# Attention in pairs of heads with float32r halves, one power for two norms, layernorm inside the chunk loop

## The chip, the cores and the metric

The program runs on one core of a Trainium2 chip, as one launch. The metric is the device time of that core in microseconds (us), the median of several runs. The engines are named as the profile names them: PE multiplies matrices (PEld is its weight load), DVE, ACT and POOL work on 128 partitions elementwise, SP issues most of the DMAs, and each follows its own list of instructions. They meet only at semaphores.

## The reference

Two sequences of 1024 tokens with 128 features go through four blocks, each behind a layernorm and with a residual:

```
x = x + attention(layernorm(x), wq, wk, wv)
x = x + experts(layernorm(x), router_w, W1, b1, W2, b2)
x = x + state_space(layernorm(x), norm_w, in_proj_w, conv_w, ...)
x = x + experts(layernorm(x), router_w, W1, b1, W2, b2)
```

The attention has 16 heads of 8 features, with rotary positions on q and k, `scores = q k^T / sqrt(8)`, a softmax over all 1024 keys and the product with v. The experts take the best of 8 per token, with a capacity of 320 tokens each; what does not fit goes to expert 0, and each is a 128-512-128 relu network. The state space starts with an RMS norm of its own input (which is a layernorm), projects to a gate, 512 channels and 4 step widths, convolves over 4 tokens, and runs a decaying recurrence over the tokens:

```
u = rmsnorm(x, norm_w);  z, xBC, dt = split(u @ in_proj_w.T)
xBC = silu(conv(xBC) + conv_b);  dt = softplus(dt + dt_bias)
y = scan(x * dt, dt * A, B, C) + D * x
return res + rmsnorm(y * silu(z), gnorm_w) @ out_proj_w.T
```

## The kernel before

Everything is fp32 unless said. Tokens lie on partitions, in 16 tiles of 128 (8 per sequence). The program is raw: each engine's order is written out by hand, and a helper such as `past` makes it wait for a semaphore's count.

**Attention.** A unit is a head of a sequence; there are 32. q and k are cut into three 16-bit parts each, and the nine products of parts are summed in one matmul: 72 rows, filled up to 96. The parts go from SBUF to DRAM (`qparts_dram`, `kparts_dram`, L463) and SP's `load` (L447, L449) reads them back into `qa` and `ka` in the layout of the matmul. A unit has 8 tiles of queries and is worked in two passes. In the first, `max_scores` (L1299, two matmuls of 512 columns per tile) fills one of two pairs of banks, `mbank`, and DVE's `maxima` (L737) takes the negative maximum of a row. POOL cuts the maxima into three parts (L564 to L572), PE transposes them (L1306), ACT copies them (L1107), and SP writes them as three more rows of `qa` (L455), so that the second product, `scores` (L1313, 99 rows), has the maximum taken off already. In this pass the keys are on partitions: 16 blocks of 128 x 512 per unit, in two banks `ebank`, and ACT takes the exponential of each (L1097). `values_product` (L1326) multiplies with the values, as four column tiles of 32 in one bank. Every two units the result is copied (L1114), transposed (L1336), summed and divided (L746, L748, L577), and at the end of a sequence added to x (L754).

The loop `groups` has 8 rounds of 4 units, the middle six as a hardware loop. The maxima run two units ahead of the exponentials. After the first round SP issues all loads for later stages in one piece (`later_loads`), with the clearing of the experts' sorted rows in DRAM (L420, L422) among them.

**State space.** At its entry DVE adds the experts' rows (L878) and takes statistics; POOL takes `var ** -0.5` (L537) for the layernorm; from that DVE works out the RMS scale, POOL takes a second power (L537, `rms`), DVE writes `xn` (L947) and ACT scales it into `un` (L1171; `un` shares its space with `gate`), which PE transposes (L1262) and projects (L1505 the step widths, L1514 the rest). DVE does softplus (L916 to L931) and then the convolution (L959). A loop over 16 chunks of 128 tokens follows, with PE, DVE, ACT and POOL each at a stage of a different chunk; its last step per chunk adds to x (L1027). Only behind that loop comes the layernorm of the second experts (L689, L692, L537, L700), 8 tiles at a time, and then transposes and the router (L1382).

**End.** After the last experts DVE adds their rows (L878), and ACT issues one DMA of 1 MB (L1247).

## Time and profile before

| what | us |
| --- | --- |
| runs | 902.6, 902.84, 903.88 (median 902.84) |
| span of the profiled execution | 905.2 |
| last exp of the attention starts | 507.90 |
| state space: first addition of expert rows | 628.15 |
| last addition of the chunk loop | 780.19 |
| output DMA issued | 899.67 |
| busy: PE, DVE, ACT, POOL | 723.8, 586.7, 427.4, 231.2 |

The profile is one execution with a clock reading at each instruction. In rows of the timeline the first number is the start in the span, the second the time from the first to the last end of the instructions that the row joins (their count is the `x` at the end of the shape), then engine, line, operation, `written<-read` and shapes; the bracket is how long the engine had been idle and what ended that. `x2` of an fp32 matmul can be one matmul in two records.

### The profile page before, as it was taken

The numbers are of one execution on the slowest core, as the hardware profiler recorded it, in microseconds if no ns is written. First come the engines' busy times: TensorE is split into PE (matmuls) and PEld (weight loads), VectorE is DVE, ScalarE is ACT, GpSimd is POOL, SyncE is SP. The second block draws the span as 40 slices with busy tenths as digits, with TensorE's granted clock in tenths as the row PEclk, the third lists the DMA queues.
The fourth block names the chain that finished last, engine by engine and source line by source line (L and its number), as shares of the span: only waits on it lengthen the run. The fifth ranks groups of instructions, "written<-read, shape, count | busy, mean of one in ns | idle before, by whom it ended". The sixth has DMA issues, their size and how long they took to land.

```text
span 905.2 us, 13763 instructions
## 1 busy us (share of the span) xinstructions
PE 723.8 (80%) x4299; PEld 349.2 (39%) x4299; DVE 586.7 (65%) x1082; ACT 427.4 (47%) x816; POOL 231.2 (26%) x386
## 2 busy tenths in 40 slices
PE   4749990599999999999998598894567789589891
PEld 2402220132333223333322146673214679446671
DVE  5667771377877778777785379233486877689331
ACT  1614770377777777677776442111474542132110
POOL 3820110011101111011111006144413456315252
PEclk9857996699999999999999999997688989899996
DMA  3230169110101111110100001302000000001303
GB/s 108 70 110 18 46 109 76 34 51 26 44 21 39 37 38 33 33 36 26 50 15 24 0 2 56 90 30 68 1 1 0 1 1 2 1 4 57 92 30 109
DMA packets 47539, 35.93 MB, mean 40 GB/s; under 512 B 11452, under 2 KB 38632, under 8 KB 47496
## 3 DMA queue, kind: packets, MB, share of 16 engines
q1 hardware_dynamic: 43064, 29.92, 13.4%
q0 software_dynamic: 2368, 4.41, 1.5%
q10 hardware_dynamic: 2064, 1.05, 0.4%
q8 instruction: 24, 0.39, 0.2%
q14 instruction: 19, 0.16, 0.1%
HBM read 22.17 MB, written 13.01 MB: 39 GB/s over the span
## 4 chain that ended last, share of the span: by engine, by line
PE 37%; DVE 22%; issue 16%; POOL 9%; SPq 6%; ACT 4%; DMA 4%; POOLq 1%; DVEq 0%; ACTq 0%
PE obank L1326 10%; PE ebank L1313 8%; PE mbank L1299 7%; POOL y_dram L626 4%; DVE before L846 4%; DVE xbc L959 4%; DVE negmax L737 4%; DVE before L844 2%; ACT probs L1097 2%; DVE stats L689 1%; PE mbank L1465 1%; DVE xn L700 1%; PE mbank L1545 1%; SPq L424 1%; SPq L420 1%
## 5 line engine op out<-in xcount | busy, mean ns | idle before, releaser
L737 DVE TENSOR_REDUCE negmax<-mbank 128x1 f32<-128x1024 f32 x256 | 302.0, 1217 | 125.0 <-PE mbank L1299 121.7
L1097 ACT ACTIVATE probs<-ebank 128x512 f32<-128x512 f32 x512 | 279.5, 595 | 154.9 <-PE ebank L1313 154.8
L1313 PE MATMUL ebank<-qa,ka 99*128 99x512 bf16 x512 | 163.1, 390 | 39.6 <-DMA qa<-maxrows 30.2
L1299 PE MATMUL mbank<-ka,qa 96*128 96x512 bf16 x512 | 141.7, 398 | 18.3 <-DMA ka<-kparts_dram 13.0
L1326 PE MATMUL obank<-probs,vstage 128*32 128x512 f32 x1024 | 138.1, 611 | 7.8 <-POOL vstage L595 6.3
L1313 PEld LDWEIGHTS ebank<-qa,ka 99*128 99x128 bf16 x512 | 41.8, 97 | 195.4 <-ACT probs L1097 147.6
L1299 PEld LDWEIGHTS mbank<-ka,qa 96*128 96x128 bf16 x512 | 48.3, 99 | 85.5 <-DVE negmax L737 21.6
L564 POOL TENSOR_TENSOR maxparts<-negmax,zeros 128x8 bf16<-128x8 f32 x32 | 6.4, 200 | 273.9 <-DVE negmax L737 273.9
L615 POOL DMA_INDIRECT sorted_dram<-xn,slot x32 | 40.3, 1260 | 67.8 <-DVE slot L831 60.4
L626 POOL DMA_INDIRECT y_dram<-y_sb,dest x42 | 39.4, 939 | 62.5 <-DVE y_sb L908 53.3
L1122 ACT ACTIVATE hidden<-mbank,b1T 128x320 f32<-128x320 f32 x28 | 14.8, 528 | 76.5 <-PE mbank L1465 76.5
L959 DVE SCALAR_TENSOR_TENSOR xbc<-before_conv,conv_w,xbc 128x512 f32<-128x512 f32 x48 | 42.0, 887 | 5.6 <-ACT xbc L1194 4.5
L577 POOL TENSOR_TENSOR att<-osum,orec 128x128 f32 (+1 forms) x16 | 7.6, 472 | 126.8 <-DVE orec L748 126.8
L1326 PEld LDWEIGHTS obank<-probs,vstage 128*32 128x32 f32 x1024 | 20.6, 108 | 49.1 <-issue 38.2
L846 DVE TENSOR_SCALAR before<-prow,r 128x512 bf16<-128x512 f32 x96 | 39.2, 480 | 0.0
L1514 PE MATMUL mbank<-xnT,winT 128*128 128x512 f32 x48 | 29.4, 720 | 9.2 <-ACT before_conv L1186 6.4
L1465 PE MATMUL mbank<-sortedT,w 128*128 128x320 f32 x112 | 35.0, 461 | 0.0
L1407 PE MATMUL obank<-w,hidden 128*128 128x128 f32 x256 | 33.5, 281 | 1.8 <-DVE y_sb L901 1.8
L1432 PEld LDWEIGHTS mbank<-onehot,before 128*128 128x128 bf16 x512 | 21.4, 96 | 28.2 <-DVE before L846 10.7
L1432 PE MATMUL mbank<-onehot,before 128*128 128x8 bf16 x512 | 25.0, 167 | 7.8 <-DVE before L844 4.6
L1407 PEld LDWEIGHTS obank<-w,hidden 128*128 128x128 f32 x256 | 30.1, 191 | 2.1 <-issue 2.1
L1122 ACT ACTIVATE hidden<-ebank,b1T 128x512 f32<-128x512 f32 x16 | 11.0, 687 | 35.1 <-PE ebank L1397 35.1
(223 smaller groups left out, 957.7 us busy)
## 6 DMA issues: line engine op xcount, KB each, us to landing
qa<-qparts_dram SPq DMA_DIRECT2D x96, 48.0 KB
ka<-kparts_dram SPq DMA_DIRECT2D x32, 144.0 KB
w<-in_L_ffn_W_dram SPq DMA_DIRECT2D x16, 256.0 KB, 2.6
sorted_dram<-zeros SPq DMA_DIRECT2D x2, 1120.0 KB, 18.5
y_dram<-y_sb SPq DMA_DIRECT2D x8, 256.0 KB, 2.6
gathered<-y_dram SPq DMA_DIRECT2D x8, 256.0 KB, 3.7
sorted_x<-sorted_dram SPq DMA_DIRECT2D x14, 129.0 KB, 2.3
qparts_dram<-parts SPq DMA_DIRECT2D x6, 256.0 KB, 3.1
```

Of the source, the lines that this page charges most:

```text
L615: pool.indirect_dma_start(sorted_dram[f][:, :], bass.IndirectOffsetOnAxis(ap=slot[:, i:i + 1], axis=0), xn[:, i, :], None).then_inc(s_scat ...
L626: pool.indirect_dma_start(y_dram[f][:, :], bass.IndirectOffsetOnAxis(ap=dest[0:n, e, m:m + 1], axis=0), y_sb[0:n, yi % 2, m, :], None).the ...
L737: dve.tensor_reduce(negmax[:, j % 2, i:i + 1], mbank[:, i % 2, :], AX.X, ALU.max, negate=True).then_inc(s_mx, 1)
L846: ins = dve.tensor_scalar(before[:, n % RANK_RING, :], columns, pj, None, ALU.is_lt if g < j // 4 else ALU.is_le)
L959: ins = dve.scalar_tensor_tensor(conv_out(u), before_conv[:, c, b, h * HALF + w:h * HALF + w + HALF], conv_w[:, c, w:w + 1], conv_out(u), ...
L1097: act.activation(probs[:, (i // 2) % 4, (i % 2) * HALF:(i % 2 + 1) * HALF], bank[4 + i % 2], ACT.Exp, scale=ATT_SCALE).then_inc(s_pr, 1)
L1299: ins = pe.matmul(bank[2 * (i % 2) + h], qa[0:KROWS, slot, i * P:(i + 1) * P], ka[0:KROWS, slot, h * HALF:(h + 1) * HALF], start=True, sto ...
L1313: pe.matmul(bank[4 + i % 2], ka[0:KROWS + PARTS, slot, (i // 2) * P:(i // 2 + 1) * P], qa[0:KROWS + PARTS, slot, (i % 2) * HALF:(i % 2 + 1 ...
L1326: ins = pe.matmul(bank[6][q:q + VCOL, :], vstage[:, vslot, 2 * k + e, :], probs[:, (2 * k + e) % 4, h * HALF:(h + 1) * HALF], start=(k == ...
L1407: ins = pe.matmul(bank[6][:, (i % 4) * D:(i % 4 + 1) * D], hidden[:, g % 2, c, (i % 4) * P:(i % 4 + 1) * P], w2[:, 0, c, :], start=(c == 0 ...
L1432: ins = pe.matmul(bank[g][:, i * EXPERTS:(i + 1) * EXPERTS], before[:, n % RANK_RING, i * P:(i + 1) * P], onehot[:, j, :], start=(j == 0 a ...
L1465: pe.matmul(bank[i][:, 0:CAP], w1[:, e, i * P:(i + 1) * P], sortedT[:, (e - 1) * CAP:e * CAP], start=True, stop=True).then_inc(s_h, 1)
```

## The change

**Attention.** q and k are now two halves: `hi` is ACT's copy into the type float32r, `lo` what DVE (for the second sequence POOL) finds left. Four products of halves make 32 rows (`PROD`), with up to two rows for the maxima and a fill to 64 (`EXP_K`); the first pass uses 33 (`MAX_K`). `unit_rows` copies the rows inside SBUF, with no DRAM between. The two heads of a pair sit at partitions 0 and 64 (`SIDE`) of `qs` and `ks`:

```diff
+        def unit_rows(eng, p, u):
+            slot, b, h = p % QK_RING, p // (PAIRS // 2), (2 * p + u) % HEADS
+            cols, rows, top = slice(b * SEQ, (b + 1) * SEQ), slice(h * HD, (h + 1) * HD), SIDE * u
+            for c in range(2):
+                eng.dma_start(qs[top + c * 2 * HD:top + (c + 1) * 2 * HD, slot, :].bitcast(F32),
+                              halves[rows, 0, :, cols].bitcast(F32)).then_inc(s_load[slot], 16)
...
+            def max_scores(m):
...
+                past(pe, s_mdone, item - 1)
+                for u in range(2):
+                    k = slice(SIDE * u, SIDE * u + MAX_K)
+                    ins = pe.matmul(mbank[:, item % 2, u * HALF:(u + 1) * HALF], qs[k, slot, i * P:(i + 1) * P],
+                                    ks[k, slot, h * HALF:(h + 1) * HALF], start=True, stop=True)
+                ins.then_inc(s_mfill, 1)
...
+            def scores(e):
...
+                past(pe, *bank_free(item))
+                k = slice(SIDE * u, SIDE * u + EXP_K)
+                pe.matmul(bank_of(item), ks[k, slot, i * P:(i + 1) * P], qs[k, slot, h * HALF:(h + 1) * HALF],
+                          start=True, stop=True).then_inc(s_efill, 1)
```

There are 16 pairs of 8 steps. A step has four blocks of scores (two per head), two or three fills of maxima (each both heads, one tile of queries, half of the keys) and the values product of the step before. Twenty fills come ahead of step 0, among them PE's values and the second sequence's projections (`first_fill`, through the exp banks), whose rope is POOL's now (`rope_all`). The exponentials use three banks, and five once the fills are through (`bank_of`). One DVE reduce takes a fill's two rows of maxima, so their number and size stay; per pair come a minimum of halves (`both_halves`), and a reciprocal and two products (`out_of`) in place of sums, and POOL adds each pair to x (`residual`). Everything is unrolled:

```diff
+        def fills_by(s):
+            return min(LEAD + 2 * s, FIRST_LEAD + 3 * s, FILLS)
...
+            for s in range(ATT_STEPS + OUT_STEP - BT + 1):
...
+                    scores(4 * s)
+                    scores(4 * s + 1)
+                fills = range(fills_by(s), fills_by(s + 1))
+                for m in fills[0:1]:
+                    max_scores(m)
+                if s < ATT_STEPS:
+                    scores(4 * s + 2)
+                for m in fills[1:]:
+                    max_scores(m)
+                if s < ATT_STEPS:
+                    scores(4 * s + 3)
+                if 1 <= s <= ATT_STEPS:
+                    values_product(s - 1)
```

PE inside the attention loop, before: two units' work in turn, scores (L1313) of one, maxima (L1299) of a later one, values (L1326).

```order
L1313 MATMUL ebank<-qa,ka 128x512 x2
L1326 MATMUL obank<-probs,vstage 32x512 x4
L1313 MATMUL ebank<-qa,ka 128x512 x2
L1299 MATMUL mbank<-ka,qa 128x512 x4
L1313 MATMUL ebank<-qa,ka 128x512 x2
L1326 MATMUL obank<-probs,vstage 32x512 x4
```

PE at the same place after: L1486 are scores, L1463 maxima (one fill is a row x2), L1500 values; `tbank` is the third exp bank.

```order
L1486 MATMUL tbank<-qs,ks 128x512
L1486 MATMUL ebank<-qs,ks 128x512
L1463 MATMUL mbank<-ks,qs 128x512 x2
L1486 MATMUL ebank<-qs,ks 128x512
L1463 MATMUL mbank<-ks,qs 128x512 x2
L1486 MATMUL tbank<-qs,ks 128x512
L1500 MATMUL obank<-probs,values 32x512 x4
```

The four score matmuls and four maximum matmuls per four values tiles are the same in number; the fills now stand one at a time between the scores.

**Loads.** SP's loads for later stages are spread over the pairs. SP before, at the end of the first round: all of them between one unit's rows of maxima (L455) and the next unit's parts (behind fifteen more loads).

```order
L455 DMA qa<-maxrows 1x8x128 x3
L410 DMA router<-in_L_ffn_router_w_dram 8x128
L411 DMA b1rows<-in_L_ffn_b_dram 32x128
L412 DMA b<-in_L_ffn_b_dram 128x1024
L414 DMA left<-in_left_dram 128x8
L415 DMA own_row<-in_own_row_dram 128x16
L416 DMA tri_tiny<-in_tri_tiny_dram 128x896
L420 DMA sorted_dram<-zeros 2240x1x128
L422 DMA sorted_dram<-in_spare_row_dram 2240x1
L420 DMA sorted_dram<-zeros 2240x1x128
L422 DMA sorted_dram<-in_spare_row_dram 2240x1
L424 DMA win_rows<-in_L_attn_b_in_proj_w_dram 128x6x128
```

SP after, around the tenth and eleventh pair: L532 are rows of maxima, L448 to L452 the halves of a pair three ahead, L480 and L485 the cleared rows.

```order
L532 DMA qs<-maxrows 2x8x128 x2
L448 DMA qs<-halves 16x1x1024 x2
L450 DMA ks<-halves 16x1x1024
L452 DMA ks<-halves 16x1x1024
L448 DMA qs<-halves 16x1x1024 x2
L450 DMA ks<-halves 16x1x1024
L452 DMA ks<-halves 16x1x1024
L480 DMA sorted_dram<-zeros 2240x1x128
L485 DMA sorted_dram<-in_spare_row_dram 2240x1
L532 DMA qs<-maxrows 2x8x128 x2
```

Each pair's rows now stand ahead of one small batch, and the clearing is in two batches.

**Entry of the state space.** The layernorm's scale and the combined scale of layernorm and RMS norm are both powers of the variance alone, so POOL takes one power for each; the combined one comes first. DVE writes 12 tiles of `un` straight from x, ACT the last four, and DVE writes `xn`, which only the residual needs, after them. Two projections go ahead of the step widths on PE, and DVE convolves one block ahead of softplus and one inside it.

```diff
+                    dve.tensor_scalar(norms[:, 0, tl], meanvar[:, tl, 1], EPS, None, ALU.add)
+                    dve.tensor_scalar(norms[:, 1, tl], meanvar[:, tl, 1], 1.0 + EPS, EPS * EPS, ALU.mult, ALU.add).then_inc(s_ln, 1)
```

**Chunk loop.** The layernorm of the second experts is done tile by tile: per chunk, DVE also does the statistics of the tile five chunks back, and the later steps of tiles further back, and POOL one power. The transposes behind the loop wait tile by tile (`m_tile`), in the order 0, 2, 1, 3, and so does the router.

```diff
+                    if 5 <= i:
+                        tile_stats(i - 5)
+                    if 6 <= i:
+                        tile_moments(i - 6)
+                    if 7 <= i:
+                        tile_variance(i - 7)
+                    if 9 <= i:
+                        tile_normalised(i - 9)
```

DVE before, in one chunk late in the loop: L1027 adds to x, L1019 sums, L990 to L1014 are other chunks' stages.

```order
L1014 TENSOR_TENSOR yg<-y_dx,gate 128x256
L1027 SCALAR_TENSOR_TENSOR x<-tbank,ysum,x 128x128
L1019 TENSOR_SCALAR ysum<-obank 128x1
L990 TENSOR_TENSOR y_before<-mbank,grown 128x256
L973 TENSOR_TENSOR cb<-mbank,upto 128x128
L977 TENSOR_TENSOR xd<-mbank,dt 128x256
```

DVE after, in the same chunk: L1114 adds to x, L1120 to L1135 are the layernorm's four steps.

```order
L1101 TENSOR_TENSOR yg<-y_dx,gate 128x256
L1114 SCALAR_TENSOR_TENSOR x<-tbank,ysum,x 128x128
L1106 TENSOR_SCALAR ysum<-obank 128x1
L1120 BN_STATS stats<-x 128x6
L1125 BN_AGGR meanvar<-stats 128x2
L1130 TENSOR_SCALAR rstd<-meanvar 128x1
L1135 TENSOR_SCALAR xn<-x,meanvar,rstd 128x128
L1077 TENSOR_TENSOR y_before<-mbank,grown 128x256
L1060 TENSOR_TENSOR cb<-mbank,upto 128x128
L1064 TENSOR_TENSOR xd<-mbank,dt 128x256
```

Four instructions now stand between the sum and the products that PE waits for.

**Output.** Each quarter of x leaves as soon as it is added:

```diff
-            act.wait_ge(s_x, 1)
-            act.dma_start(out.rearrange("b (t p) d -> p (b t) d", p=P), x[:]).then_inc(s_out, 16)
+            for g in range(4):
+                tiles = slice(4 * g, 4 * g + 4)
+                act.wait_ge(s_x, g + 1)
+                act.dma_start(out.rearrange("b (t p) d -> p (b t) d", p=P)[:, tiles, :], x[:, tiles, :]).then_inc(s_out, 16)
```

## Rows read from the trace of the kernel before

**Rows 1.** Stretches: from:to, length, busy us of PE, PEld, DVE, ACT, POOL, clock, DMA

```profile
251.20:301.30 50.10, 48.24 (x269) 15.23 (x269) 38.92 (x39) 36.26 (x70) 6.06 (x26) 1.00 0.10 34
482.00:486.00 4.00, 2.00 (x12) 0.67 (x14) 3.93 (x16) 1.40 (x3) 0.00 (x0) 1.00 0.29 70
```

**Rows 2.** Groups by line: busy us, mean ns of one, idle us before and its releasers

```profile
L737 DVE TENSOR_REDUCE negmax<-mbank 128x1 f32<-128x1024 f32 x256 | 302.0, 1217 | 125.0 <-PE mbank L1299 121.7 <-POOL maxrest L566 2.4 <-POOL maxparts L568 0.9
L1097 ACT ACTIVATE probs<-ebank 128x512 f32<-128x512 f32 x512 | 279.5, 595 | 154.9 <-PE ebank L1313 154.8
L1313 PE MATMUL ebank<-qa,ka 99*128 99x512 bf16 x512 | 163.1, 390 | 39.6 <-DMA qa<-maxrows 30.2 <-ACT probs L1097 8.8
...
L1313 PEld LDWEIGHTS ebank<-qa,ka 99*128 99x128 bf16 x512 | 41.8, 97 | 195.4 <-ACT probs L1097 147.6 <-issue 36.9
...
L1407 PEld LDWEIGHTS obank<-w,hidden 128*128 128x128 f32 x256 | 30.1, 191 | 2.1 <-issue 2.1
...
L748 DVE RECIPROCAL orec<-osum 128x16 f32<-128x16 f32 x16 | 4.1, 254 | 0.5
```

**Rows 3.** Timeline of PE within one unit of the steady loop

```profile
262.17 0.60 PE L1313 MATMUL ebank<-qa,ka 99*128 99x512 bf16 x2
...
262.61 1.03 PE L1299 MATMUL mbank<-ka,qa 96*128 96x512 bf16 x4
...
264.26 1.06 PE L1326 MATMUL obank<-probs,vstage 128*32 128x512 f32 x8
...
265.26 0.60 PE L1313 MATMUL ebank<-qa,ka 99*128 99x512 bf16 x2
```

**Rows 4.** Timeline of the start, up to the first exponentials

```profile
16.62 3.97 DVE L700 TENSOR_SCALAR xn<-x,meanvar,rstd 128x128 f32<-128x128 f32 x8 [1.75 <-POOL rstd L537]
16.88 1.02 PE L1284 MATMUL mbank<-xnT,wT 128*128 128x512 f32 x2
...
17.73 1.02 PE L1285 MATMUL mbank<-xnT,wT 128*128 128x512 f32 x2
...
52.09 1.86 PE L1299 MATMUL mbank<-ka,qa 96*128 96x512 bf16 x4 [12.96 <-DMA ka<-kparts_dram]
...
53.15 9.42 DVE L737 TENSOR_REDUCE negmax<-mbank 128x1 f32<-128x1024 f32 x8 [5.52 <-PE mbank L1299]
...
73.99 1.09 ACT L1097 ACTIVATE probs<-ebank 128x512 f32<-128x512 f32 x2 [9.32 <-PE ebank L1313]
```

**Rows 5.** Timeline of SP's queue where the loads for later stages stand

```profile
130.29 7.59 SPq L420 DMA_DIRECT2D sorted_dram<-zeros  x1
```

**Rows 6.** Timeline of the attention's end

```profile
505.01 2.16 ACT L1097 ACTIVATE probs<-ebank 128x512 f32<-128x512 f32 x4 [0.72 <-PE ebank L1313]
...
507.90 1.09 ACT L1097 ACTIVATE probs<-ebank 128x512 f32<-128x512 f32 x2 [0.72 <-PE ebank L1313]
...
512.86 1.23 DVE L754 TENSOR_TENSOR x<-x,att 128x1024 f32<-128x1024 f32 x1 [0.53 <-POOL att L577]
```

**Rows 7.** Timeline of the state space's entry

```profile
637.59 3.24 POOL L537 TENSOR_TENSOR rms<-rms,neghalf 128x8 f32<-128x8 f32 x2
...
642.81 1.12 PE L1262 MATMUL obank<-ident,gate 128*128 128x128 f32 x4 [22.44 <-ACT gate L1171]
...
652.95 0.23 DVE L916 TENSOR_TENSOR sp_tmp<-ebank,dt_bias 128x64 f32<-128x64 f32 x1 [10.54 <-PE ebank L1521]
```

**Rows 8.** Timeline of the chunk loop's last rounds and of what follows it

```profile
770.36 0.29 DVE L973 TENSOR_TENSOR cb<-mbank,upto 128x128 f32<-128x128 f32 x1 [0.71 <-PE mbank L1549]
...
785.44 4.19 DVE L700 TENSOR_SCALAR xn<-x,meanvar,rstd 128x128 f32<-128x128 f32 x16
...
791.58 2.63 PE L1382 MATMUL ebank<-xnT,routerT 128*32 128x512 f32 x8
```

**Rows 9.** DMA issues: count, KB each, median us from issue to landing

```profile
y_dram<-y_sb SPq DMA_DIRECT2D x8, 256.0 KB, 2.6
...
out_dram<-x ACTq DMA_DIRECT2D x1, 1024.0 KB, 5.1
```

More of the change, by code:

```diff
@@ L605, in _, with rope_sum @@
-            groups(pool, body)
-            weigh(PAIRS - 1)
+            pool.memset(values_flat[:, UNITS * BT * UCOL:], 0.0)
+            pool.memset(values[:, :, :, HD], 1.0).then_inc(s_pool, 1)
+            def rope_sum(n):
+                pool.wait_ge(s_projc, n)
+                pool.tensor_tensor(rope_a[:, n % RING, :], rope_a[:, n % RING, :], rope_b[:, n % RING, :], ALU.add).then_inc(s_rs, 1)
+            for n in range(1, 5):
+                rope_sum(n)
+            rsqrt(0, rstd, [1])
@@ new lines, in _ @@
+            for m in range(FIRST_LEAD):
+                maximum(m)
+            for s in range(ATT_STEPS + OUT_STEP - BT + 1):
+                if s >= OUT_STEP and (s - OUT_STEP) % BT == 0:
+                    out_of((s - OUT_STEP) // BT)
+                for m in range(fills_by(s), fills_by(s + 1)):
+                    maximum(m)
+                if 2 * s + LEAD + 2 == FILLS:
+                    both_halves(PAIRS - 1)
+                if s == ATT_STEPS - 10 and stage >= 1:
+                    dve.wait_ge(s_res, PAIRS // 2)
+                    layernorm(0, 1)
+                if s == ATT_STEPS - 8 and stage >= 1:
+                    normalise(0, 1)
@@ L919, in softplus @@
                 dve.scalar_tensor_tensor(q, v, -1.0, v, ALU.mult, ALU.min).then_inc(m_dt, 1)
+            def softplus():
+                v, e, z, z2, p, q = (sp_tmp[:, i, :] for i in range(6))
                 dve.wait_ge(m_de, 1)
@@ L1367, in _ @@
-            pe.wait_ge(s_ones, 1)
-            groups(pe, body)
-            values_product(UNITS - 1, 1, 3)
-            out_transpose(PAIRS - 1, UNITS)
+            transpose_tiles(0, xn, range(0, 2))
+            for n in range(1, 5):
+                side, h = (n - 1) // 2, (n - 1) % 2
+                pe.wait_ge(s_trc, h + 1)
+                past(pe, s_projc, n - 2)
+                rhs = xnT[:, h * HALF:(h + 1) * HALF]
+                pe.matmul(bank[(2 * n) % 4], wT[:, side, :], rhs, start=True, stop=True)
+                pe.matmul(bank[(2 * n + 1) % 4], wT[:, 3 + side, :], rhs, start=True, stop=True).then_inc(s_proj, 1)
```

834 lines of the change are left out of this document (449 added, 385 removed).

## The prediction

> **What bounds the kernel now.** The page's span is 905.2 us, 2.4 above the runs' median of 902.84; the sum below is made against the span and 2.4 is taken off at the end. The attention ends near 509, so more than half of the span is one loop. The first view is the table by stretches. A steady group of four heads takes 50.10 us, of which PE is busy 48.24, DVE 38.92 and ACT 36.26, at a granted clock of 1.00 [rows 1]: PE is the bound there. A head has 16 blocks of scores, so four of them, which I call a step, cost 50.10 / 16 = 3.13 us. The second view is the groups by line: 256 reduces on DVE of 1217 ns and 512 exps on ACT of 595 ns wait mostly for PE, and PE's scores wait 30.2 us for the rows of maxima that SP brings [rows 2]. The third is PE's timeline, read from start to start: a pair of score matmuls takes 262.61 - 262.17 = 0.44 (0.22 each, as 16-bit parts), and four column tiles of the values product, in fp32, take 265.26 - 264.26 = 1.00 [rows 3]. Four maximum matmuls run from 262.61 to about 263.5, again 0.22 each. So 8 x 0.22 = 1.76, the values (1.00) and the transpose and hand-overs (0.37) make the 3.13.
>
> **Attention, the step.** The changed step has the same blocks: four scores, two fills of maxima with two matmuls each, four values tiles. The two heads of a pair sit at partitions 0 and 64 with at most 64 rows each, where a head took 96 to 99 before, and the operands are float32r.
>
> DVE: two reduces over 1024 elements. Back to back the old ones take 9.42 / 8 = 1.18 [rows 4], so 2.36. Every eight steps a reciprocal, two products of 128x64 and a minimum of 128x16 come on top. The reciprocal is 0.25 [rows 2]; at that price for each the four are 1.0, at that of the 128x1024 residual, 1.23 [rows 6], they would be 4.9. They have 16 to 64 columns, so I take 1.0, or 0.12 a step. DVE: 2.48.
>
> ACT: four exps, back to back 2.16 / 4 = 0.54 [rows 6], and every eight steps two small copies, at most an exp each: 2.16 + 0.14 = 2.30.
>
> PE: what the trace of before doesn't show is the price of a float32r matmul of 64 rows, and whether one at partition 0 runs beside one at partition 64. The low end is a pair at the price of one 16-bit matmul: 4 x 0.22 + 1.00 + 0.07 = 1.95. One after the other it is 8 x 0.22 + 1.07 + 0.3 = 3.13, as now. The high end is the fp32 matmul of 512 columns, 17.73 - 16.88 = 0.85 [rows 4]. I take the low end, with half of the scores alone (a single bank comes free): about 2.2. The weight load of a 4-byte operand is 191 ns, of a 16-bit one 97 [rows 2]; both are under 0.22 and hidden if they overlap the matmul before. A less busy PE need not lose its clock: at 482 it is busy 2.00 of 4.00 us at 1.00 [rows 1].
>
> The Trainium skill, "TensorE: Matmul & The Clock Gate", Part 3, The mechanism, states that matmuls on different row groups start some 4 ns apart and that a weight load overlaps a running matmul only where the row group differs. By it PE has the 1.95 and the step stays DVE's; without the overlap it would be 3.13. No row of before has two row groups, so the trace can't decide it.
>
> So DVE becomes the bound at 2.48, with ACT 0.18 below. Each has two or three banks and PE serves both in a fixed order, so some waits remain. Before, PE lost 1.9 of 50.1 as the bound [rows 1], 0.12 a step; I take that, and the step is **2.60**. DVE's bare work is the lower end, 2.36; 3.13 the upper one.
>
> The 256 fills are done after 20 of them ahead of step 0, and two or three per step until step 117. The last 11 steps have no reduce and five exp banks: ACT's 2.30 each, 25.3. The five banks are worth little, since ACT is the bound there either way; with three banks I would add 0.1 a step, 1 us.
>
> **Attention, the start.** The first maximum waits 12.96 for rows that travel to DRAM and back until 52.09, and ahead of the rope DVE normalises batch 1 for 3.97 [rows 4]. Both leave the path: halves go straight from SBUF to SBUF, and batch 1 comes after. That gives 52.09 - 12.96 - 3.97 = 35.2. If the new transfer takes as long as the old pair, the gain is the 3.97 alone and the first maximum is at 48. From 35.2 it is 1.1 to the first reduce, then 20 reduces of 1.18 = 23.6, then about 2 for the last hand-over: first exp at 62, where it was 73.99 [rows 4]. In the same stretch PE makes the values and batch 1's projections, 12 fills of some 0.85, 10 us, beside 9 to 18 of maxima: covered by DVE's 23.6. At the half clock it would be up to 38 and cost 14.
>
> The end of the loop: 62 + 117 x 2.60 + 25.3 = 391.5. Before it is 507.90 + 1.09 = 509.0 [rows 6]. **-117.5.**
>
> **Loads on SP.** Before, all loads for later stages are queued at one place, and SP is held for 7.59 us by one of them [rows 5]; the scores' 30.2 us of waiting [rows 2] are its consequence. After, one small batch stands behind each pair's rows. This is no term of its own: the 2.60 is an absolute step that has no such stall. A batch with the cleared rows (7.59 and its neighbours) still stands behind two pairs, but a pair lasts 8 x 2.60 = 20.8 us and its rows are loaded three pairs ahead, so it is covered. Put all together, it would cost up to those 30.
>
> **The tail of attention.** The residual of 1.23 on DVE after the last head [rows 6] becomes one small POOL addition per pair. The rest of the chain stays: **-1**, between 0 and -2.
>
> **Entry of the state space.** Before, two powers stand in series on POOL, the second pair 3.24 from 637.59, then ACT scales 16 tiles, and PE starts at 642.81; DVE's softplus starts at 652.95 [rows 7]. After, one power gives the combined scale, and the first eight tiles, whose power is then long done, are made as soon as DVE has written the last variances, one power ahead of that 637.59, near 636. PE can start near 637.5, 5 earlier, and a projection is now ahead of softplus, so DVE starts sooner than that. Against it, DVE makes 12 of these tiles itself, 12 x 0.26 = 3.1 by the spacing of a tile in 785.44's row, 4.19 / 16 [rows 8]. **-5**, between 0 and -8.
>
> **Layernorm in the chunk loop.** Per chunk DVE gets statistics, moments, variance and a normalise, about 0.26 for the last and as much again for the others: 0.6. DVE waits 0.71 in each chunk for PE [rows 8], which covers it; where it doesn't, ten chunks of 0.1 to 0.3 cost 1 to 3. After the loop the 16 normalises, 4.19 from 785.44, leave the path, and with them the statistics ahead of them, but the last five tiles' chain of some 4 us stays. The router starts at 791.58 [rows 8]; it needs the last tile, now near 784.2, its transpose and copy, so 786. Gain 5.5, less 1.5 for the loop: **-4**, between +1 and -6.5.
>
> **Output.** One transfer of 1024 KB lands in 5.1, one of 256 KB in 2.6 [rows 9]. Three of the four go out ahead of the last addition: **-2.5**.
>
> The sum: 905.2 - 117.5 - 1 - 5 - 4 - 2.5 = 775.2, less 2.4: **773**.
>
> **The rivals.** *PE stays the bound.* The halves don't overlap, or the 4-byte weight loads show. Then the step is 3.13 and 117 x 0.53 = 62 are lost: 835. For it speaks that PE is full now and that the number of matmuls is the same; against it that each needs half of the rows only. This is also the case in which the pairs don't do what they are built for.
>
> *Hand-overs.* Three engines within 0.3 us of each other, with PE in a fixed order between them, may lose twice to three times the 0.12: a step of 2.85, 29 more: 802.
>
> *Slower: float32r streams at the fp32 rate.* With 0.85 per pair instead of 0.22 [rows 4] the step is 4 x 0.85 + 1.07 + 0.3 = 4.8, so 117 x 2.2 + 8 for the last eleven = 265 more: 1038. The place is PE's scores and fills. It decides from the point where 117 steps eat the 130 of the sum: 2.60 + 1.11 = 3.71, which is 0.58 per pair. Against it: the code keeps the rest that is left after a copy into the new type and multiplies that too, so the type holds fewer bits than fp32, and fewer bits need fewer passes; how few, no row tells.
>
> The Trainium skill, "FP8 and Floating Point Precision", TensorE Precision Notes, lists two ways of 4-byte operands: true FP32 in four passes, and a reduced form that is truncated as it is read. For the first the trace agrees (0.85 against 0.22). By the second the scores are at 0.22 and this rival falls; no row of before has it.
>
> **How the numbers follow.** Forecast 0.60, with 752 to 795 as its own range (step 2.45 to 2.75, and the small terms); hand-overs 0.13; PE the bound 0.19; fp32 rate 0.06; something else that eats the gain 0.02. The range reaches to PE's case: 752 to 840. A measurement of this kernel tells about 0.2% from no change. All cases but the last two are faster by 7% or more: faster 0.92, same 0.01, slower 0.07.
>
> **What would show it.** In the stretches of the changed loop DVE should be busy over 90% and PE 75 to 88% at clock 1.00; eight steps should take 20.8 us. PE's timeline should show two scores or two maxima with one start. PE over 95% means the first rival, starts 0.85 apart the third, no engine over 88% the second. First maximum at 35, first exp at 62, attention's end at 391; no wait of PE for rows of maxima over 2 us. From the loop's last addition to the router 6 us instead of 11. The forecast falls if the step is above 2.8, or if the first exp comes after 75.

## The result: 0.885 of the time before, and the profile after

| | before | after |
|---|---|---|
| median | 902.72 us (901.66 to 903.88) | 799.02 us (797.41 to 801.10) |
| ratio | | 0.885 [0.882, 0.888] |
| span of the profiled execution | 905.2 us | 798.3 us |
| end of the last exponential | 509.0 | 411.4 |
| from there to the state space's first addition on VectorE | 119.2 | 118.8 |
| from that addition to the router's first matmul | 163.4 | 153.6 |
| from the router's first matmul to the last addition's end | 108.0 | 111.5 |
| from the last addition's end to the end of the span | 5.6 | 3.0 |

So 103.7 us are gone where 129.8 were forecast. The attention gave 97.6 of the 117.5 that it was to give; the rest came out within 1 us of the forecast, but for 3.5 us lost in the second experts. The last 3 of the 26 us are in the forecast's end: it took 2.4 off the sum because the profiled execution of the kernel before was that much longer than the median, and the one after is 0.7 shorter than its own.

The page of the kernel after (its span, the busy time of the engines, and the clock in 40 slices):

```profile
span 798.3 us, 11734 instructions
...
PE 677.8 (85%) x4283; PEld 368.0 (46%) x4283; DVE 578.9 (73%) x1105; ACT 405.4 (51%) x780; POOL 204.0 (26%) x242
...
PEclk9696999999999999999998999967899999999897
```

Its table by stretches, in the columns of [rows 1]: the first steps, the steady loop, and the last eleven steps.

```profile
60.00:74.00 14.00, 11.90 (x44) 5.43 (x46) 11.15 (x11) 5.96 (x12) 6.50 (x6) 0.52 0.00 1
240.00:270.00 30.00, 29.70 (x185) 11.70 (x184) 26.73 (x27) 23.87 (x47) 0.90 (x3) 1.00 0.31 48
...
391.00:412.00 21.00, 19.53 (x130) 6.30 (x128) 2.75 (x11) 20.09 (x41) 1.78 (x2) 1.00 0.01 2
```

In the steady loop PE looks full (29.70 of 30), as in [rows 1], and DVE is at 89%. Neither says which of them sets the step. The timeline of one plain step does; the number in brackets is how long the engine stood idle, and behind the arrow what ended it:

```profile
250.46 0.50 PE L1486 MATMUL ebank<-qs,ks 64*128 64x512 f32 x1
...
250.47 0.50 PE L1486 MATMUL tbank<-qs,ks 64*128 64x512 f32 x1
...
250.80 0.39 PE L1463 MATMUL mbank<-ks,qs 33*128 33x512 f32 x2
...
251.00 0.60 ACT L1245 ACTIVATE probs<-ebank 128x512 f32<-128x512 f32 x1 [0.54 <-PE tbank L1486]
251.03 0.39 PE L1486 MATMUL ebank<-qs,ks 64*128 64x512 f32 x1
...
251.06 0.59 PE L1463 MATMUL mbank<-ks,qs 33*128 33x512 f32 x2
251.24 2.36 DVE L812 TENSOR_REDUCE negmax<-mbank 128x2 f32<-128x1024 f32 x2 [0.24 <-PE mbank L1463]
...
251.65 0.18 PEld L1486 LDWEIGHTS ebank<-qs,ks 64*128 64x128 f32 x1 [0.41 <-ACT probs L1245]
251.65 0.49 PE L1486 MATMUL ebank<-qs,ks 64*128 64x512 f32 x1
...
252.07 1.07 PE L1500 MATMUL obank<-probs,values 128*32 128x512 f32 x8
253.06 0.18 PEld L1486 LDWEIGHTS tbank<-qs,ks 64*128 64x128 f32 x1 [0.84 <-ACT probs L1245]
```

Read it from 250.46 to 253.06, 2.60 us. Every engine waits once: DVE 0.24, ACT 0.54, and PE 0.41, which shows at the weight load alone, because the last matmul before it (251.06) is drawn as busy until 251.65. What closes is a **circle**: the first scores of a step start at 250.46, their exponential 0.54 later; it takes 0.60 and hands its bank, one of three, to the step's fourth scores 0.05 later; behind these, after 0.42, stands the values product on PE, and 0.99 later the next step's first scores. 0.54 + 0.60 + 0.05 + 0.42 + 0.99 = 2.60. The forecast had 2.60 too, but as the mean with the work of a pair in it; its plain step was 2.48. Over eight steps the values products are 21.96 apart, 2.75 a step: the transpose of the maxima makes one step 0.42 longer and the output's transposes another 0.58.

Two matmuls that use different halves of the rows do start together (250.46 and 250.47).

The start, answering to [rows 4], PE's first maximum and ACT's first exponential:

```profile
34.93 0.79 PE L1463 MATMUL mbank<-ks,qs 33*128 33x512 f32 x2 [13.28 <-DMA ks<-halves]
...
63.34 0.60 ACT L1245 ACTIVATE probs<-ebank 128x512 f32<-128x512 f32 x1 [3.56 <-PE tbank L1486]
```

The groups by line, as in [rows 2]:

```profile
L812 DVE TENSOR_REDUCE negmax<-mbank 128x2 f32<-128x1024 f32 x256 | 302.5, 1221 | 39.9 <-PE mbank L1463 39.6
...
L1486 PE MATMUL ebank<-qs,ks 64*128 64x512 f32 x326 | 131.8, 478 | 1.4 <-DMA qs<-maxrows 0.9 <-ACT probs L1245 0.5
...
L1486 PEld LDWEIGHTS ebank<-qs,ks 64*128 64x128 f32 x326 | 52.3, 186 | 89.8 <-ACT probs L1245 67.5 <-issue 15.9 <-DMA qs<-maxrows 1.4
```

PE's wait for the rows of maxima fell from 30.2 to 0.9 us. DVE waits 39.9 us for PE, where 125.0 before; as it waits in every plain step (the 0.24 above), its own work alone doesn't set the step.

The state space's entry, DVE and POOL, answering to [rows 7]:

```profile
547.09 4.17 POOL L701 TENSOR_TENSOR x<-x,xn 128x2048 f32<-128x2048 f32 x1 [4.31 <-DVE xn L1031]
547.62 5.76 DVE L1042 SCALAR_TENSOR_TENSOR xbc<-before_conv,conv_w,xbc 128x512 f32<-128x512 f32 x3 [0.53 <-ACT xbc L1336]
553.30 0.22 DVE L984 TENSOR_TENSOR sp_tmp<-ebank,dt_bias 128x64 f32<-128x64 f32 x1
...
553.69 2.32 DVE L1042 SCALAR_TENSOR_TENSOR xbc<-before_conv,conv_w,xbc 128x512 f32<-128x512 f32 x3
```

Three convolution steps take 5.76 us beside POOL's residual addition, and the next three, of the same shape, 2.32 without it.

The chunk loop on DVE, and the router behind it, answering to [rows 8]:

```profile
658.80 0.42 DVE L1077 TENSOR_TENSOR y_before<-mbank,grown 128x256 f32<-128x256 f32 x1
659.86 0.29 DVE L1060 TENSOR_TENSOR cb<-mbank,upto 128x128 f32<-128x128 f32 x1 [0.64 <-PE mbank L1724]
...
663.17 0.28 DVE L1120 BATCH_NORM_STATS2 stats<-x 128x6 f32<-128x128 f32 x1
...
663.48 0.34 DVE L1135 TENSOR_SCALAR xn<-x,meanvar,rstd 128x128 f32<-128x128 f32 x1
663.74 0.42 DVE L1077 TENSOR_TENSOR y_before<-mbank,grown 128x256 f32<-128x256 f32 x1
...
683.80 1.80 PE L1556 MATMUL ebank<-xnT,routerT 128*32 128x512 f32 x8
```

A chunk takes 663.74 - 658.80 = 4.94. DVE still waits 0.64 behind y_before, nearly the 0.71 of [rows 8]; the four new steps (663.17 to 663.74) stand ahead of it.

### The profile page after: what moved, and what is told of

It reads as the page before. It is cut to its first block, busy times and chain, and to the rows that moved or that the text cites. A ratio compares the mean times of both kernels' runs of the same rounds, so it can differ in the third digit from the quotient of the medians.

```text
span 798.3 us, 11734 instructions
## 1 busy us (share of the span) xinstructions
PE 677.8 (85%) x4283; PEld 368.0 (46%) x4283; DVE 578.9 (73%) x1105; ACT 405.4 (51%) x780; POOL 204.0 (26%) x242
## 4 chain that ended last, share of the span: by engine, by line
PE 48%; DVE 22%; issue 11%; POOL 7%; ACT 6%; DMA 4%; SPq 1%; ACTq 0%; POOLq 0%; DVEq 0%
PE obank L1500 13%; PE ebank L1486 9%; PE mbank L1463 7%; PE tbank L1486 5%; DVE xbc L1042 5%; POOL y_dram L688 5%; DVE before L915 4%; ACT probs L1245 3%; DVE before L913 2%; PE mbank L1639 2%; PE mbank L1510 1%; PE obank L1581 1%; DVE y_dx L1095 1%; DVE negmax L812 1%; DMA gathered<-y_dram 1%
## 5 line engine op out<-in xcount | busy, mean ns | idle before, releaser
L812 DVE TENSOR_REDUCE negmax<-mbank 128x2 f32<-128x1024 f32 x256 | 302.5, 1221 | 39.9 <-PE mbank L1463 39.6
L1245 ACT ACTIVATE probs<-ebank 128x512 f32<-128x512 f32 x326 | 183.5, 609 | 53.1 <-PE ebank L1486 35.7
L1500 PE MATMUL obank<-probs,values 128*32 128x512 f32 x1024 | 137.3, 608 | 1.5 <-ACT probs L1245 0.9
L1486 PE MATMUL ebank<-qs,ks 64*128 64x512 f32 x326 | 131.8, 478 | 1.4 <-DMA qs<-maxrows 0.9
L1463 PE MATMUL mbank<-ks,qs 33*128 33x512 f32 x512 | 115.5, 437 | 15.2 <-DMA ks<-halves 13.3
L1245 ACT ACTIVATE probs<-tbank 128x512 f32<-128x512 f32 x170 | 103.8, 610 | 11.9 <-PE ebank L1486 7.9
L1486 PEld LDWEIGHTS ebank<-qs,ks 64*128 64x128 f32 x326 | 52.3, 186 | 89.8 <-ACT probs L1245 67.5
L1486 PE MATMUL tbank<-qs,ks 64*128 64x512 f32 x170 | 80.5, 474 | 1.3 <-ACT probs L1245 0.3
L1463 PEld LDWEIGHTS mbank<-ks,qs 33*128 33x128 f32 x512 | 52.2, 190 | 34.6 <-issue 15.4
L1486 PEld LDWEIGHTS tbank<-qs,ks 64*128 64x128 f32 x170 | 31.8, 187 | 48.8 <-ACT probs L1245 44.9
L1500 PEld LDWEIGHTS obank<-probs,values 128*32 128x32 f32 x1024 | 20.2, 108 | 34.5 <-ACT probs L1245 25.0
```

The source lines that it names most:

```text
L812: dve.tensor_reduce(negmax[:, p % 2, :, h, i], mbank[:, max_item(m) % 2, :].rearrange("p (u n) -> p u n", u=2), AX.X, ALU.max, negate=True ...
L1245: act.activation(probs[:, s % PROB_RING, e % 2, e % 4 // 2 * HALF:(e % 4 // 2 + 1) * HALF], bank_of(item), ACT.Exp, scale=ATT_SCALE).then_ ...
L1463: ins = pe.matmul(mbank[:, item % 2, u * HALF:(u + 1) * HALF], qs[k, slot, i * P:(i + 1) * P], ks[k, slot, h * HALF:(h + 1) * HALF], start ...
L1486: pe.matmul(bank_of(item), ks[k, slot, i * P:(i + 1) * P], qs[k, slot, h * HALF:(h + 1) * HALF], start=True, stop=True).then_inc(s_efill, 1)
L1500: ins = pe.matmul(bank[6][q:q + VCOLS, :], values_flat[:, v:v + VCOLS], probs[:, s % PROB_RING, u, h * HALF:(h + 1) * HALF], start=(i == 0 ...
```

## The experiments

The expectations call three theories A, B and C. A: the circle sets the step. B: TensorE has no time left, whatever the order. C: VectorE's work sets it, as the prediction had it. All times stand beside the 799.02 of the changed kernel; the median of the kernel before was 901 to 905 beside these runs. A kernel that ran once, with a profile, has one time; the changed kernel's ten lie between 795.08 and 801.35, so a single time a few us away counts only together with its trace.

**The values product ahead of the fourth scores.** The same instructions in another order.

```diff
                 for m in fills[1:]:
                     max_scores(m)
-                if s < ATT_STEPS:
-                    scores(4 * s + 3)
                 if 1 <= s <= ATT_STEPS:
                     values_product(s - 1)
+                if s < ATT_STEPS:
+                    scores(4 * s + 3)
```

> The values product of a step is moved one place forward on PE, from behind the step's fourth scores to ahead of them; nothing else changes. The changed kernel's plain step is 2.61 us. Theory A, a circle between PE and ACT: with three exp banks the fourth scores wait for the step's first exp, the values product (0.99) stands behind them, and the next step's first exp waits for the scores behind that, so 0.60 + 0.42 + 0.99 + 0.54 = 2.6. Then the move breaks the circle, and the step falls to what DVE's two reduces allow, 2.40 to 2.50, and the whole to 775 to 786. Theory B, PE's own work is the bound (it shows 99% busy): the same matmuls, so 2.61 and about 798. Theory C, the reduces and their hand-over are the bound: 2.61 and about 798 as well.

824.12 us: 25 slower. The direction that I expected of A was wrong. The timeline of a step, from one values product to the next:

```profile
253.86 1.06 PE L1500 MATMUL obank<-probs,values 128*32 128x512 f32 x8
...
254.86 0.50 PE L1486 MATMUL tbank<-qs,ks 64*128 64x512 f32 x1
...
255.39 0.60 ACT L1245 ACTIVATE probs<-tbank 128x512 f32<-128x512 f32 x1 [0.82 <-PE ebank L1486]
...
256.04 0.18 PEld L1486 LDWEIGHTS tbank<-qs,ks 64*128 64x128 f32 x1 [0.66 <-ACT probs L1245]
...
256.71 0.16 PEld L1500 LDWEIGHTS obank<-probs,values 128*32 128x32 f32 x8 [0.37 <-ACT probs L1245]
```

The circle is still there and merely entered elsewhere: product 1.00, scores to exponential 0.53, exponential 0.60, hand-over 0.05, and now the next step's third scores, which take over that bank, with a fill of maxima behind them, 0.67: 2.85 in place of 2.60. The fill had stood outside of the circle. B and C had forecast no change; but a worse order could slow a kernel in which either holds, so this run alone decides little between the three. Of A it shows that the circle's sum gives the step again, and that the order given was the better one.

**Half an exponential.** Each exponential takes 256 of its 512 columns, and the values product reads them twice (the output is another one).

```diff
-    act.activation(probs[..., h * HALF:(h + 1) * HALF], bank_of(item),
+    act.activation(probs[..., h * HALF:h * HALF + HALF // 2], bank_of(item)[:, 0:HALF // 2],
```

> Each exp takes 256 of its 512 columns (the values product reads that half twice, so that its size stays); the output is not the reference's. An exp then takes some 0.38 us instead of 0.60. Theory A (circle of PE and ACT): the plain step falls by up to 0.2, to DVE's 2.40 to 2.45. Theory B (PE's own work) and theory C (the reduces): the step stays at 2.61.

776.40 us. The plain step is 2.39 to 2.47. The exponential went from 0.60 to 0.38, 0.22, and the step gave most of it until DVE filled it:

```profile
240.00:270.00 30.00, 29.27 (x194) 12.11 (x193) 28.64 (x29) 16.26 (x50) 1.77 (x6) 1.00 0.32 60
```

DVE is now busy 28.64 of 30. ACT was idle for a fifth of the time before and a shorter exponential still gained: so it lay on the circle. B falls, since PE had the same work; the forecast's bound, DVE, is the next one, some 0.15 to 0.2 below.

**Half a maximum.** The reduce takes 512 of 1024 elements (the maxima aren't exact).

```diff
-    mbank[:, max_item(m) % 2, :].rearrange("p (u n) -> p u n", u=2),
+    mbank[:, max_item(m) % 2, :].rearrange("p (u n) -> p u n", u=2)[:, :, 0:HALF // 2],
```

> Each reduce of the maxima reads 512 of its 1024 elements, so it takes some 0.65 us instead of 1.18; the maxima are not the reference's. Theory C (the reduces bound the step): the plain step falls below 2.4. Theory A (circle of PE and ACT) and theory B (PE's own work): the plain step stays at 2.61, only the fills ahead of step 0 go faster, so the first exp comes up to 8 us earlier.

792.69 us. The pair of reduces fell from 2.36 to 1.29, and DVE's idle time rose by what it gave:

```profile
241.99 1.29 DVE L812 TENSOR_REDUCE negmax<-mbank 128x2 f32<-128x512 f32 x2 [1.31 <-PE mbank L1463]
```

The plain step stayed at 2.61. Of the 6 us, 1.6 come from the start, where DVE does the maxima alone (the first values product is that much earlier), and some 3 from the step with the transpose of the maxima, 2.82 for 3.03 in each of 15 pairs. C falls. The expectation's other half missed: the first exponential came at 62.85 for 63.34, 0.5 earlier and not up to 8, so the reduces alone don't set the start either. PE is as full there as they are: from 50 to 55 us it is busy 5.00 of 5 in both kernels, with DVE at 4.81 in the changed one and at 2.73 here.

**Both heads on the same rows.** The second head's operands are read from partition 0 too (the output is another one).

```diff
-    k = slice(SIDE * u, SIDE * u + EXP_K)
+    k = slice(0, EXP_K)
```

and the same for the maxima with MAX_K.

> Both heads of a pair use the rows at partition 0 in the scores and the fills (the second head's rows are loaded but not used; the output is not the reference's). The number and size of the matmuls stay. If two matmuls at partitions 0 and 64 run beside each other in the changed kernel (a pair of scores 0.33 us, a fill 0.25), then here a pair costs 0.5 to 0.8, the plain step 3.2 to 4.0, and the whole 70 to 160 us more. If they only follow each other closely, nothing changes and the whole stays at about 798.

876.35 us, the plain step 3.07, a little under the 3.2 expected. The starts of two scores, 0.01 apart in the changed kernel, are 0.34 apart:

```profile
299.79 0.50 PE L1486 MATMUL tbank<-qs,ks 64*128 64x512 f32 x1
300.13 0.40 PE L1486 MATMUL ebank<-qs,ks 64*128 64x512 f32 x1
```

This is the prediction's first rival made real: it had the step at 3.13. The pairing is worth 77 us, three quarters of the whole gain. The rule of the Trainium skill that the prediction cited ("TensorE: Matmul & The Clock Gate", Part 3, The mechanism) has matmuls on other row groups start some 4 ns apart; the changed kernel's rows agree to their last digit, 0.01 us.

**Scores in float32.** Both kinds of scores matmuls read the same bytes as float32.

```diff
-    pe.matmul(bank_of(item), ks[k, slot, ...], qs[k, slot, ...],
+    pe.matmul(bank_of(item), ks[k, slot, ...].bitcast(F32), qs[k, slot, ...].bitcast(F32),
```

and the same for the maxima.

> The two kinds of scores matmuls take their operands as float32 in place of float32r; nothing else changes. It prices the prediction's third rival, in which float32r would have been no faster than float32. The prediction's bound for a pair of 32-row matmuls at the slow rate was 0.85 us where the changed kernel's trace shows 0.33. Four pairs a step (two for the exponential, two for the maxima) at 0.85 and the values product's 0.99 make 4.4 us a step in place of 2.61, with the transposes 4.5: 117 steps x 1.8 = 210 more, 1010 us, with TensorE without idle time. If float32 pairs do not run side by side as the float32r ones do, each pair is two such matmuls one behind the other, and the time is well above 1100. If the type makes no difference to the rate, 798.

1060.69 us: the prediction's third rival, which had 1038. The values products are 4.74 apart (its step was 4.8):

```profile
307.25 1.07 PE L1500 MATMUL obank<-probs,values 128*32 128x512 f32 x8
311.99 1.07 PE L1500 MATMUL obank<-probs,values 128*32 128x512 f32 x8
```

That is 0.3 above the 4.4 of the expectation, which had no hand-overs in it and came to 1010. The type is worth 262 us: without it the change would have been a loss of 158.

**Three banks to the end.** The five late banks are left out; the ring stays at three.

```diff
-            if item < wide_from:
+            if item >= 0:
```

(and the same where a bank is waited for)

> The exps keep three banks to the end, where the changed kernel goes to five once the maxima are through. The prediction's view: ACT bounds the last eleven steps either way, so 1 us more, about 799. Theory A (the circle first scores, exp, fourth scores, values product, which three banks close): the last steps, 1.96 from values product to values product in the changed kernel, go to 2.61 as the others, and 8 to 10 of them cost 5 to 7 us: about 805.

804.32 us, 5.3 slower. Two values products in a row near the end, in the changed kernel and then here:

```profile
407.52 1.06 PE L1500 MATMUL obank<-probs,values 128*32 128x512 f32 x8
409.48 1.07 PE L1500 MATMUL obank<-probs,values 128*32 128x512 f32 x8
```

```profile
412.73 1.06 PE L1500 MATMUL obank<-probs,values 128*32 128x512 f32 x8
415.33 1.06 PE L1500 MATMUL obank<-probs,values 128*32 128x512 f32 x8
```

The last steps stay at 2.61, although they have no reduces, where the changed kernel's come down to 1.96; from the first exponential of the last eleven to the end it is 29.0 us for 23.4. With more banks the circle opens and ACT sets the step; the prediction's 1 us for the banks was five times too low.

**Values in 16 bits.** Probabilities and values become bfloat16, so that a product's column tiles take less of PE.

```diff
-        probs = sb("probs", [P, PROB_RING, 2, SEQ])
+        probs = sb("probs", [P, PROB_RING, 2, SEQ], BF16)
```

(the same for the values)

> Probabilities and values are written as 16-bit floats, so the values product is one pass instead of four, 0.25 us instead of 0.99 (the output is less exact). Theory A: the circle shrinks to 0.54 + 0.60 + 0.05 + 0.43 + 0.25 = 1.9, below DVE's two reduces, so that the step becomes what the prediction took it for, DVE's: 2.36 to 2.48 plain, 2.50 to 2.60 with what comes per pair, and the whole 776 to 786. If the step falls below 2.36, DVE's reduces are not as long as read; if it stays at 2.61, theory A falls.

823.02 us: 24 slower, where 776 to 786 were expected. The clock halved near 60 us, as it does in the changed kernel, and here it didn't come back until the attention's end:

```profile
100.00:150.00 50.00, 49.01 (x214) 29.20 (x214) 40.90 (x43) 36.33 (x72) 1.80 (x6) 0.50 0.30 59
...
300.00:330.00 30.00, 29.50 (x131) 17.35 (x130) 24.86 (x25) 22.15 (x44) 0.90 (x3) 0.50 0.51 61
```

The plain step is 2.75 at 1.2 GHz. What it would be at 2.4 GHz, this run can't tell; nor why the clock stayed down. It ran once, and doesn't say what a shorter values product does to the circle.

**Later loads all at once.** All loads for later stages are put behind the first pair's rows.

```diff
-                if 1 <= p <= EXPERTS:
-                    expert_weights(p - 1)
-                if p in (EXPERTS + 1, EXPERTS + 2):
-                    clear_sorted(p - EXPERTS - 1)
-                    spare_rows(p - EXPERTS - 1)
+                    for e in range(EXPERTS):
+                        expert_weights(e)
+                    for f in range(2):
+                        clear_sorted(f)
+                        spare_rows(f)
```

(with them the last two groups)

> All later loads of the sync engine (the experts' weights, the cleared rows, the spare rows) are put behind the first pair of heads in place of one group to each pair. The prediction gave the spreading of these loads no term of its own and said that putting them together could cost up to 30 us. If the spreading matters, the scores of a later pair wait for their rows (an idle time of TensorE or its weight load with the rows' DMA as what ended it, several us, in one of the pairs 1 to 3), and the time is up to 828. If it does not, every wait of the steady steps stays at 2.61 and the time is 797 to 801.

838.53 us: 40 slower. One wait holds nearly all of it (SP's queue and PE):

```profile
113.61 4.95 SPq L485 DMA_DIRECT2D sorted_dram<-in_spare_row_dram  x1
...
145.01 1.47 SPq L532 DMA_DIRECT2D qs<-maxrows  x2
...
147.83 0.79 PE L1484 MATMUL ebank<-qs,ks 64*128 64x512 f32 x1 [35.77 <-DMA qs<-maxrows]
```

SP issues loads from 96 to 145 us, and the third pair's rows of maxima stand in its queue behind them. The steps after it are 2.61 again.

**The layernorm behind y_before.** The four steps of a tile are called behind state_output's y_before instead of ahead of it, and POOL's power comes one chunk later.

```diff
+                    if 1 <= i <= TILES:
+                        tile_steps(i - 1)
...
-                    if 5 <= i:
-                        tile_stats(i - 5)
...
+                    if TILES <= i:
+                        tile_steps(i)
```

> In the chunk loop DVE's four layernorm steps stand behind the product that reads the state (y_before) instead of ahead of it, and POOL's power one chunk later; the same instructions. Theory: PE waits for y_before, so the steps ahead of it lie on the path though DVE idles 0.64 behind it; then a late chunk goes from 4.94 to 4.43 us as before the change, and the whole is 4 to 5 us shorter, about 794. Rival: the loop is longer by DVE's or POOL's added work wherever it stands; then 4.94 and 798 stay.

797.00 us, ratio 0.882 [0.879, 0.886]: not told apart from the changed kernel by its times. Its trace does show the chunk at 4.43 (DVE):

```profile
651.63 0.41 DVE L1077 TENSOR_TENSOR y_before<-mbank,grown 128x256 f32<-128x256 f32 x1
656.06 0.42 DVE L1077 TENSOR_TENSOR y_before<-mbank,grown 128x256 f32<-128x256 f32 x1
```

So the same work, put into DVE's wait, is free, and ahead of the wait it costs 0.51 a chunk.

**No residual on GpSimd.** POOL's addition is cut from 128 columns a tile to one (the output is another one).

```diff
-    pool.tensor_tensor(x[:], x[:], xn[:, :, 0:D], ALU.add).then_inc(m_res, 1)
+    pool.tensor_tensor(x[:, :, 0:1], x[:, :, 0:1], xn[:, :, 0:1], ALU.add).then_inc(m_res, 1)
```

> At the state space's entry POOL's addition of 128x2048 to x is cut to one column per tile (the output is not the reference's). In the changed kernel it takes 4.17 us from 547.09, and beside it three convolve steps on DVE take 5.76 us instead of 2.6. If POOL's addition slows DVE, those three take 2.6, softplus starts 3 us earlier, and the whole is 2 to 3 us shorter, 795 to 796. If DVE waits for something else there, nothing changes.

793.99 us, one time. The three convolution steps beside it:

```profile
547.14 2.33 DVE L1042 SCALAR_TENSOR_TENSOR xbc<-before_conv,conv_w,xbc 128x512 f32<-128x512 f32 x3 [0.41 <-ACT xbc L1336]
```

2.33 for 5.76: POOL's addition had slowed them. In the kernel before, the same addition (L635) took 4.17 from 642.41, while DVE was idle until 652.95. From POOL's power ahead of it to the router it is 140.48 us, where the changed kernel has 143.95.

**Both mended, and the changed kernel once more.** The layernorm as above, and the residual in DVE's normalising pass: x becomes x * (1 + rstd) - mean * rstd.

```diff
-                pool.tensor_tensor(x[:], x[:], xn[:, :, 0:D], ALU.add).then_inc(m_res, 1)
...
+                dve.tensor_scalar(rstd[:], norms[:, 0, :], 1.0, None, ALU.add)
+                link(dve.scalar_tensor_tensor(shift[:], meanvar[:, :, 0], -1.0, norms[:, 0, :], ALU.mult, ALU.mult))
+                for i in range(TILES):
+                    ins = dve.tensor_scalar(x[:, i, :], x[:, i, :], rstd[:, i:i + 1], shift[:, i:i + 1],
+                                            ALU.mult, ALU.add)
```

> Two edits together: the layernorm's four small steps of a tile are put behind VectorE's y_before of the chunk (as in the run that moved them alone, chunk 4.43 in place of 4.94, about -4.5 for the span), and the residual addition of the state space's entry, which GpSimd did beside VectorE's convolutions, is folded into VectorE's normalising pass: x becomes x*(1+rstd) - mean*rstd with two scalars a tile, and GpSimd's addition is gone (the run that cut it gained 3.5 at the entry). What it costs is two more small VectorE operations ahead of the pass, about 0.3 together, and the state space's own input must come from the same pass. If both theories hold the gains add: -4.5 -3.5 +0.3 = -7.7, about 791 us, ratio to the kernel before about 0.876. If VectorE has no room for it at the entry, 795 or more.

> The changed kernel itself, on the same chip and beside the same runs of the kernel before as the run with the two edits of the layernorm and the residual: 797 to 801 us, ratio 0.882 to 0.888. The theory of the two edits wants this one about 8 us above the other; if the two lie within 2 us of each other, the edits give nothing.

| | median | lowest to highest of six | ratio to before |
|---|---|---|---|
| both mended | 793.21 us | 789.30 to 794.19 | 0.877 [0.875, 0.880] |
| changed kernel again | 797.62 us | 795.08 to 801.35 | 0.883 [0.880, 0.886] |

Each of the six times of the one lies below all six of the other; the medians are 4.4 us apart where 7.7 were expected. From POOL's power to the router the two traces differ by 142.75 - 135.83 = 6.9 us; against the first execution of the changed kernel it is 8.1, where the layernorm alone gave 5.1 and the residual alone 3.5, so the parts add within 0.5 us against the first execution and within 1.7 against the second. 1.0 is lost again in the second experts (108.0 us against 107.0). This version beats both kernels.

The second execution of the changed kernel also bears on the 3.5 us that the second experts lost. The same stretch in the first and in the second:

```profile
738.00:747.00 9.00, 7.85 (x20) 5.02 (x21) 2.33 (x8) 1.58 (x3) 0.00 (x0) 0.62 0.65 168
```

```profile
738.00:747.00 9.00, 9.00 (x48) 6.90 (x48) 3.86 (x12) 2.11 (x4) 0.00 (x0) 1.00 0.53 137
```

The clock fell in the one execution and not in the other, and the second experts took 111.5 and 107.0 us, against 108.0 in the kernel before. It fell in that stretch in the run with the loads at once too (0.62 from 777 to 786). So the 3.5 us go with the execution; that they are a cost of the change isn't shown.

## Why the prediction was right, and which step failed

**The number.** 799 lies in the stated range of 752 to 840, and 4 us above the 795 to which the forecast's own range went. What held it was the room left for the first rival, which didn't come about, so being right in the time is in part luck: the step's bound was another one than forecast.

**The attention's step: the mechanism failed, the size by 6% (2.75 for 2.60).** The prediction made DVE the bound: "So DVE becomes the bound at 2.48", with 0.12 added for hand-overs. The halved reduce, with its plain step unchanged, takes that away; the halved exponential and the three banks to the end show the circle of PE and ACT through three banks, 2.60 to 2.61, and the changed order has the sum of its own circle, 2.85. The prediction's own sums of each engine's work were good (DVE 2.36 of reduces as forecast), but a sum for each engine can't hold a chain that runs through two of them. The 20 us that the attention fell short are, by the trace: 117 plain steps of 0.13, 15.2; the first steps at half the clock, 4; the work once per pair, 1.1 where DVE's 1.0 stood, 1; the first exponential at 63.3 for 62, 1.3; less 1.9 for the last eleven steps, which took 23.4 for 25.3. An exponential there takes 0.49 (1.96 / 4) and not 0.54: the 2.16 of [rows 6] runs to the end of the fourth, so a quarter of it is more than the distance of two.

**What would have shown it** was wrong as well: "PE over 95% means the first rival". PE is at 99%, and the first rival is refuted: a step of 2.61 with that rival made real being 3.07. PE's busy time held its wait of 0.41, which only the weight load's row shows.

**The rivals.** The time lies 3 us from that of the hand-over rival (802), but its sign, "no engine over 88%", wasn't there (PE 99%, DVE 89%). Its reason, PE's fixed order between the engines, is part of what was found; what the 20 us are is one fixed chain, though, not waits spread over three engines. The other two were well priced: same rows 3.07 for 3.13, float32 4.74 for 4.8.

**The start.** First maximum 34.9 for 35.2, first exponential 63.3 for 62: right in the sums, not in their parts. The wait of 12.96 did not leave the path: PE's first maximum still waits 13.28 for its rows. From the first transfer to that maximum it is 8.7 us (from 26.25) where it was 17.8 (from 34.27), so 9.1 came where 12.96 were taken off, and the transfer starts 8.0 earlier where 3.97 were: the two misses cancel. Behind it, not 20 reduces but 16 come ahead of the first rows of maxima; they end at 58.3 instead of 35.8 + 16 x 1.18 = 54.6, and from there to the exponential it is 5.0 where 2 stood. PE's own work in that stretch isn't covered by DVE's, as the halved reduce showed. The clock's fall to 0.52 between 60 and 74 was in none of the terms.

**The five banks.** "Worth little ... 1 us": 5.3 by the times, 5.6 by the last eleven steps.

**Loads on SP.** No term of its own: right in the changed kernel (a wait of 0.9). "Put all together, it would cost up to those 30": 40, of which 36 are one wait for rows of maxima behind a queue of 49 us.

**Entry and layernorm, -9 together: -9.8.** The parts are less good. Up to the loop's first y_before 4.8 came where 5 were forecast (69.3 us for 74.1); from there to the loop's last addition 2.8 were lost where 1.5 stood (80.7 for 77.9); behind the loop 7.7 came where 5.5 were. "DVE waits 0.71 in each chunk for PE, which covers it" is the step that failed: a wait covers only what stands in it, and the four steps stood ahead of y_before, on the way to it. They cost 0.51 in each of the six chunks that follow the convolutions, 3.1 us, and 4.0 from the first y_before to the last by the run that moved them (70.2 for 74.2). At the entry the prediction counted the powers and left out the residual's place: it costs 3.5 us, so that the 4.8 is near the 5 in part by luck. The Trainium skill, "GPSIMD Engine Reference", 1. Specifications, states that GpSimd's access to SBUF contends with VectorE instructions that have two SBUF inputs; the convolution step has two (the padded input and its own sum), and the rows agree: 5.76 against 2.33 for three.

**Output.** -2.6 for -2.5. **Tail.** -1.4 for -1, taken back by 1.0 in the first experts.

## What to carry to other kernels

Ahead of a change that gives engines equal shares, follow one bank around: from the scores through the exponential back to the scores that wait for it, in PE's order. The sum of that circle is a bound of its own: here a shorter piece of it or more banks made it shorter, another order longer, and less work on DVE left it as it was. An idle time in a table covers new work only if that work is issued where the engine waits, so look on which side of the waiting instruction it is put. And a queue that brings what the next step waits for should be given other loads in small pieces: here that was worth 40 us.

## What the runs showed of the hardware that I had not expected

- The granted clock fell to half (1.2 GHz) near 60 us in the changed kernel and came back near 74, with PE busy 3.89 of the 5 us before and 11.90 of the 14 between. With 16-bit values it stayed at 0.50 to the attention's end, more than 350 us, while PE was busy 49.01 of 50. What holds it down I don't know.
- Of float32r matmuls of 512 columns on the same rows the next starts 0.24 us later (300.13 and 300.37 in the run with both heads on the same rows); a pair on different rows takes 0.23 together (250.80 to 251.03, a fill of maxima in the changed kernel). In float32 each matmul shows as two instructions 0.43 apart, and a pair takes 0.86.
- One POOL addition of 128x2048 made DVE's convolution steps 2.5 times as long while both ran.
